# Setup steps placed in the engines' orders beside the first batch, vectors turned on TensorE, conditioning products in column tiles

**Trace summary.** The page is one execution under the profiler, slowest core; times in us unless marked ns, Lnnn a source line. Parts: engine busy times, 40 slices in busy tenths (PEclk is TensorE's granted clock), DMA queues, the critical chain, the costliest instruction groups (busy, mean ns, idle before and its releaser), DMA issues.

```text
span 1855.6 us, 37009 instructions
## 1 busy us (share of the span) xinstructions
PE 1794.4 (97%) x12232; PEld 1476.2 (80%) x12232; DVE 1381.2 (74%) x4929; ACT 1104.2 (60%) x3282; POOL 1331.7 (72%) x1117
## 2 busy tenths in 40 slices
PE   7799999999999999999999999999999999999878
PEld 5587888888888888888888888888888887887656
DVE  4213588877878787787878777788877787889993
ACT  0036577666566666666666666656666665667542
POOL 0044699977778787777878677787868778878781
PEclk9699999999999999999999999999999999999899
DMA  9400000000010000001000000100000010000000
GB/s 266 125 12 10 12 7 16 10 15 21 7 29 4 17 17 16 21 7 30 7 15 16 14 21 7 30 7 15 19 13 21 8 28 7 12 11 21 7 13 15
DMA packets 51203, 44.06 MB, mean 24 GB/s; under 512 B 17366, under 2 KB 47670, under 8 KB 50502
## 3 DMA queue, kind: packets, MB, share of 16 engines
q1 hardware_dynamic: 51014, 41.69, 8.1%
HBM read 37.38 MB, written 4.29 MB: 22 GB/s over the span
## 4 chain that ended last, share of the span: by engine, by line
PE 85%; DVE 11%; issue 1%; ACT 1%; DMA 1%; SPq 0%; ACTq 0%; DVEq 0%
PE bank L1082 73%; PE bank L1227 8%; PE bank L1157 2%; DVE work L1029 2%; DVE work L1036 1%; DVE work L1033 1%; DVE work L953 1%; DVE work L1021 1%; DVE work L1063 1%; PE bank L1312 1%; PE bank L1302 1%; DVE work L1066 1%; DVE work L981 0%; DMA w<-in_L_xcond_e_w_dram 0%; DMA out_dram<-res 0%
## 5 line engine op out<-in xcount | busy, mean ns | idle before, releaser
L645 POOL TENSOR_SCALAR work<-work 128x512 f32<-128x512 f32 x256 | 387.9, 1515 | 143.9 <-DVE work L1036 142.4
L1082 PE MATMUL bank<-work,w 128*128 128x256 f32 x1792 | 407.1, 381 | 0.0
L1082 PEld LDWEIGHTS bank<-work,w 128*128 128x128 f32 x1792 | 334.9, 191 | 44.4 <-issue 2.3
L649 POOL TENSOR_TENSOR work<-work 128x512 f32<-128x512 f32 x256 | 326.9, 1277 | 26.3 <-ACT work L812 4.9
L1082 PE MATMUL bank<-work 128*32 128x128 f32 (+6 forms) x4444 | 321.7, 345 | 9.2 <-ACT work L812 3.2
L812 ACT ACTIVATE work<-bank,nmc 128x256 f32<-128x256 f32 x512 | 218.7, 491 | 90.2 <-DVE work L1029 63.1
L1082 PEld LDWEIGHTS bank<-work 128*32 128x32 f32 (+3 forms) x4444 | 204.5, 136 | 74.1 <-issue 54.1
L1082 PE MATMUL bank<-work,wm 128*128 128x256 f32 x1024 | 241.9, 381 | 1.4 <-ACT work L766 1.2
L1227 PEld LDWEIGHTS bank<-ident,work 128*128 128x128 f32 x1536 | 179.9, 141 | 77.4 <-issue 38.8
L1227 PE MATMUL bank<-ident,work 128*128 128x128 f32 x1536 | 229.8, 277 | 11.5 <-POOL work L649 5.7
L1021 DVE MAX8 work<-bank 128x8 f32<-128x256 f32 x512 | 191.5, 415 | 61.2 <-PE bank L1082 61.1
(11 more groups left out here) (144 smaller groups left out, 2841.1 us busy)
## 6 DMA issues: line engine op xcount, KB each, us to landing
bias_row<-gate_rows SPq DMA_DIRECT2D x48, 128.0 KB, 2.9
gate_row<-gate_rows SPq DMA_DIRECT2D x48, 128.0 KB, 3.0
ctx_in<-in_ctx_dram SPq DMA_DIRECT2D x16, 256.0 KB, 3.5
w<-in_L_xcond_e_w_dram SPq DMA_DIRECT2D x6, 512.0 KB, 7.0
work<-in_L_xcond_e_w_dram SPq DMA_DIRECT2D x6, 512.0 KB, 8.7
work<-in_L_xcond_w_ada_dram SPq DMA_DIRECT2D x1, 2304.0 KB, 8.5
wm<-in_L_xcond_w_m_dram SPq DMA_DIRECT2D x1, 2048.0 KB, 11.2
res<-in_x_dram SPq DMA_DIRECT2D x16, 128.0 KB, 2.0
```

The costliest lines, as they stand in the source:

```text
L645: g.tensor_scalar(s2[:, k % 2, :], s2[:, k % 2, :], 0.5 * REPLACED, None, ALU.is_le).then_inc(mask_ready.sem, 1)
L649: g.tensor_tensor(e, e, s2[:, k % 2, :], ALU.mult).then_inc(p2_ready.sem, 1)
L1082: return nc.tensor.matmul(out_, lhsT, rhs, start=(k == 0), stop=(k == n - 1))
```

**Old kernel.**

- median of 3 runs: 1856.96 us (1855.84 to 1857.15)
- profiled execution: 1857.29 us, span of the core 1855.6 us, mean granted TensorE clock 0.986
- busy, share of the span: TensorE 97%, VectorE 74%, GpSimd 72%, ScalarE 60%

**Reference program.**

```python
# block 0: x, anchor = cond_1024, prototype_bank = ctx_1024
nx = layer_norm(x, ln_gamma, ln_beta)
weights = softmax((nx @ Wq) @ (bank @ Wk)^T * 256 ** -0.5)
evidence = weights @ (bank @ Wv)
combined = concat([nx, evidence, broadcast(anchor)])
router_probs = softmax(combined @ router_W + router_b)
h = silu(combined @ e_w1[e] + e_b1[e])                   # 3 experts, 768 -> 512
routed = sum_e router_probs[e] * (h @ e_w2[e] + e_b2[e])
g = sigmoid(silu(combined @ gate_w1 + gate_b1) @ gate_w2 + gate_b2)
x = x + g * (routed @ out_w + out_b)
# block 1: mod = cond_1024, context = ctx_1024, C = 256
m = silu(mod) @ w_ada + b_ada                            # 9 vectors of 256 a batch
x = x + g_msa * self_attn(ln(x) * (1 + sc_msa) + sh_msa) # windows of 128, shift 64, 16 heads
x = x + g_mca * topk_cross_attn(ln(x) * (1 + sc_mca) + sh_mca, context)   # top 16 of 256 keys
x = x + g_mlp * swiglu(ln(x) * (1 + sc_mlp) + sh_mlp)    # 256 -> 2 * 1024 -> 256
```

**Change tried.**

- Each engine's order gets an opening: a list that mixes the setup steps (names with `w_`) with the steps of batch 0 up to its first expert layers. `setup_done` is gone; each step waits for the load and the products that it reads, and a first use in a batch waits for the setup step that made it.
- Loads are issued in a new order, vectors first, then Wq and Wk, `x` and `ctx` of batch 0, Wv and so on; each group has its own semaphore. `x` 1 to 4 and `ctx` 1 stand among them. `wm1` and `wm2` hold temporary tiles, so their loads come last and wait.
- The vectors and `cond_1024` are loaded as 96 rows of 128 elements and turned by one transpose on TensorE.
- The conditioning products exchange operands: `cond_1024` is the stationary operand with 32 columns (both plain and through silu), and up to four such products fill column tiles of one bank; the result is turned back by transposes.
- ScalarE evicts part of the setup products. Setup steps use the four banks of the scores.
- All engines get further waits before a buffer is overwritten, in all batches.

```diff
...
+PE_OPENING = [
+    "w_vt w_tq w_tk ctxT@0 w_wqk nxT@0 w_tv kp@0 w_ev_0 w_ev_1",
+    "sc@0 w_ev_2 w_ev_3 PT@0 w_ev_4 w_ev_5 evT@0 w_ev_6 w_ev_7 w_an",
+    "w_ant w_rout w_eb2_0 w_eb2_1 H0@0 w_tw2_0 w_tw2_1 H1@0 w_tw2_2 w_tw2_3",
+    "w_w2_0 w_w2_1 w_w2_2 w_w2_3 w_tw2_4 w_tw2_5 w_w2_4 w_w2_5 lgT@0 Y0@0",
+    "H2@0 lg@0 H3@0 w_ada w_adat w_gate",
+]
+ACT_OPENING = [
+    "w_tq w_tk ctxT@0 w_tanh w_wqk nxT@0 w_tv kp@0 sc@0 PT@0",
+    "evT@0 H0@0 w_tw2_0 w_tw2_1 H1@0 w_tw2_2 w_tw2_3 w_tw2_4 w_tw2_5 lgT@0",
+    "H2@0",
+]
+DVE_OPENING = [
+    "st0@0 w_vt w_cond w_halves w_ev_0 w_ev_1 nm@0 w_ev_2 w_ev_3 p0@0",
+    "w_ev_4 w_ev_5 w_ev_6 w_ev_7 w_an w_ant w_rout w_eb2_0 w_eb2_1 w_w2_0",
+    "w_w2_1 w_w2_2 w_w2_3 w_w2_4 w_w2_5 w_rows lg@0 pr@0 mix@0 Y0@0",
+    "w_gate2 w_ada w_adat w_gate w_free",
+]
+POOL_OPENING = [
...
+PE_PLAN, ACT_PLAN, DVE_PLAN, POOL_PLAN, SP_PLAN = [plan for plan in ((PE_OPENING, PE_ORDER, PE_CLOSING), (ACT_OPENING, ACT_ORDER, ACT_CLOSING),
+    (DVE_OPENING, DVE_ORDER, DVE_CLOSING), (POOL_OPENING, POOL_ORDER, POOL_CLOSING), (SP_OPENING, SP_ORDER, SP_CLOSING))]
...
-def walk(order):
+def walk(plan):
+    opening, order, closing = plan
+    first, last = [[turn(item) for line in lines for item in line.split()] for lines in (opening, closing)]
+    special = set(first + last)
+    yield from first
     for i in range(FIRST, LAST):
         for slot in order:
             for item in slot.split():
                 name, lag = item.split("@")
-                if 0 <= i + int(lag) < B:
+                if 0 <= i + int(lag) < B and (name, i + int(lag)) not in special:
                     yield name, i + int(lag)
+    yield from last
+def turn(item):
+    name, _, b = item.partition("@")
+    return name, int(b or 0)
...
-        raw = carver()
...
+        raw = carver(LATE)
...
+        raw_q, raw_k = wm1[:, :, 6 * C:7 * C], wm1[:, :, 7 * C:8 * C]
...
@@ -472,63 +521,75 @@
         def row(v, n):
...
-            (gate_b2_all[:, 0, :], row(gate_b2, P)), (out_b_all[:, :], row(out_b, P)),
-            (bq1[:, :], col(b_qkv[0:C])), (bk1[:, :], col(b_qkv[C:2 * C])),
-            (bq2[:, :], col(b_q)), (bk2[:, :], col(b_kv[0:C])), (bm1[:, :], col(b_m1)),
-        ] + [(w1[:, 0:NC, e * RH:(e + 1) * RH], rows(e_w1[e, 0:C, :])) for e in range(E)]
-        SQUARE_LOADED, W2_LOADED, EVIDENCE_LOADED, ANCHOR_LOADED, ADA_LOADED, WEIGHTS_LOADED = [
-            16 * len(loads) for loads in (square_loads, w2_loads, evidence_loads, anchor_loads, ada_loads, weight_loads)]
-        SETUP = ([("tq", c) for c in range(NC)] + [("tk", c) for c in range(NC)] + [("tv", c) for c in range(NC)]
-                 + [("tw2", k) for k in range(6)] + [("wqk", c) for c in range(NC)] + [("w2", k) for k in range(6)]
-                 + [("ev", c, n) for c in range(NC) for n in range(0, W1_COLS, 512)]
-                 + [("eb2", e) for e in range(E)]
-                 + [("hid",), ("rout",), ("ada",)] + [("gate", s) for s in range(3)] + [("bias", s) for s in range(2)])
+        vectors = [ln_gamma, ln_beta, b_qkv[0:C], b_qkv[C:2 * C], b_q, b_kv[0:C], b_m1]
+        vectors += [e_b1[e] for e in range(E)] + [gate_b1]
+        vectors += [b_ada[3 * s * C:(3 * s + 2) * C] for s in range(3)]
+        vectors += [e_b2[e] for e in range(E)] + [b_qkv[2 * C:3 * C], b_kv[C:2 * C]]
+        vector_loads, at = [], 0
+        for vec in vectors:
+            n = vec.shape[0] // P
+            vector_loads.append((vec_rows[at:at + n, :], col(vec)))
+            at += n
+        vector_loads.append((vec_rows[at:at + NC * B, :], cond_1024.rearrange("b (c p) -> (b c) p", p=P)))
+        VECTOR_ROWS = at + NC * B
...
+            (query_key_loaded, [(raw_q, rows(Wq)), (raw_k, rows(Wk))]),
+            ("x", 0), ("ctx", 0),
+            (value_loaded, [(raw_v, rows(Wv))]),
+            (evidence_loaded, [(raw_ev[:, :, e * RH:(e + 1) * RH], rows(e_w1[e, C:2 * C, :])) for e in range(E)]
+             + [(raw_ev[:, :, GATE_COL:ROUT_COL], rows(gate_w1[C:2 * C, :])),
+                (raw_ev[:, :, ROUT_COL:W1_COLS], rows(router_W[C:2 * C, :]))]),
+            (w1_loaded, [(w1[:, 0:NC, e * RH:(e + 1) * RH], rows(e_w1[e, 0:C, :])) for e in range(E)]
+             + [(w1[:, 0:NC, GATE_COL:ROUT_COL], rows(gate_w1[0:C, :])),
+                (w1[:, 0:NC, ROUT_COL:W1_COLS], rows(router_W[0:C, :]))]),
+            (anchor_loaded, [(raw_an[:, :, e * RH:(e + 1) * RH], rows(e_w1[e, 2 * C:3 * C, :])) for e in range(E)]
+             + [(raw_an[:, :, GATE_COL:ROUT_COL], rows(gate_w1[2 * C:3 * C, :])),
+                (raw_an[:, :, ROUT_COL:W1_COLS], rows(router_W[2 * C:3 * C, :])),
+                (rout_b[0:E, :], router_b.rearrange("(e a) -> e a", a=1))]),
+            (out_w_loaded, [(raw_o, rows(out_w))]),
+            (gates_loaded, [(wg2[:, :, :], rows(gate_w2)), (gate_b2_all[:, 0, :], row(gate_b2, P)), (out_b_all[:, :], row(out_b, P))]),
+            (w2_loaded, [(w2[:, 4 * e:4 * e + 4, :], rows(e_w2[e])) for e in range(E)]),
+            ("x", 1),
+            ("ctx", 1),
+            (ada_loaded, [(raw_ada, rows(w_ada))]
+             + [(gate_bias[32 * s:32 * s + 32, :], row(b_ada[(3 * s + 2) * C:(3 * s + 3) * C], 32)) for s in range(3)]
+             + [(row_bias[32 * s:32 * s + 32, :], row(vec, 32)) for s, vec in enumerate((b_so, b_co, b_m2))]),
+            (wso_loaded, [(wso[:, :, :], rows(w_so))]), (wco_loaded, [(wco[:, :, :], rows(w_co))]),
+            (wqkv_loaded, [(wqkv[:, :, :], rows(w_qkv))]),
+            (cross_loaded, [(wq2[:, :, :], rows(w_q)), (wkv[:, :, :], rows(w_kv))]),
+            ("x", 2), ("x", 3), ("x", 4),
+            (wm1_loaded, [(wm1[:, :, :], rows(w_m1))]),
+            ("rows", 0),
+            (wm2_loaded, [(wm2[:, :, :], rows(w_m2))]),
+        ]
+        def loaded(signal_):
+            return signal_, 16 * sum(len(loads) for dst, loads in LOADS if dst is signal_)
+        SETUP = [name for name, b in walk(PE_PLAN) if name[0:2] == "w_"]
+        BY_ACT = [name for name, b in walk(ACT_PLAN) if name[0:2] == "w_" and name in SETUP]
+        BY_DVE = [name for name, b in walk(DVE_PLAN) if name[0:2] == "w_" and name in SETUP]
...
+        def setup_bank(name):
+            return S_BANKS[SETUP.index(name) % 4]
+        def written(name):
+            return setup_mm, SETUP.index(name) + 1
+        def evicted(name):
+            if name in BY_ACT:
+                return setup_act, BY_ACT.index(name) + 1
+            return setup_dve, BY_DVE.index(name) + 1
         block = ctx.enter_context(nc.Block())
         @block.sync
         def _(sp):
...
+                        load_ctx(loads)
+                    elif signal_ == "rows":
+                        sp.wait_ge(rows_ready, 1)
+                        for n in range(3):
+                            sp.dma_start(gate_rows[:, 2 * n:2 * n + 2, :], mrow[32 * n + B:32 * n + 2 * B, :, :]).then_inc(rows_stored, 16)
+                        sp.wait_ge(rows_stored, ROWS_STORED)
+                    else:
+                        if signal_ is wm1_loaded:
+                            sp.wait_ge(setup_mm, max(written(name)[1] for name in SETUP if name[0:5] == "w_w2_" or name == "w_wqk"))
+                        for dst, src in loads:
+                            sp.dma_start(dst, src).then_inc(signal_, 16)
+            for name, b in walk(SP_PLAN):
                 if name[0:4] == "bias":
                     load_bias(b, int(name[4]))
                 if name in ("gate1", "gate2"):
                     load_gate(b, int(name[4]))
                 if name == "gate3":
                     load_gate3(b)
-                if name == "ctx" and b:
...
-            g.memset(va2[:, :, :, D:2 * D], 0.0).then_inc(gaps_ready, 1)
-            for name, b in walk(POOL_ORDER):
+            for name, b in walk(POOL_PLAN):
+                if name == "w_gaps":
...
+                    if b or k:
+                        pool.wait_ge(dense_written, dense.at("PV1_0", b) if k else dense.at("PV1_1", b - 1))
                     pool.wait_ge(rs1_ready.sem, rs1_ready.at(b, k + 1))
                     g.tensor_copy(rrep1[:, :, :].rearrange("p t (h d) -> p t h d", h=HPT),
...
-            A(cond_tanh[:, :, :], cond_col[:, :, :], ACT.Tanh, scale=0.5).then_inc(cond_tanh_ready, 1)
-            act.wait_ge(setup_done, 1)
+            def setup_step(name):
+                if name == "w_tanh":
+                    act.wait_ge(*evicted("w_vt"))
+                    A(cond_tanh[:, :, :], cond_bc, ACT.Tanh, scale=0.5).then_inc(cond_tanh_ready, 1)
+                    return
+                bank = setup_bank(name)
+                act.wait_ge(*written(name))
+                if name in ("w_tq", "w_tk", "w_tv"):
+                    last = A({"w_tq": tq, "w_tk": tk, "w_tv": tv}[name], halves(bank[:, :]), ACT.Copy)
+                if name == "w_wqk":
+                    last = A(wqk[:, :, :], halves(bank[:, :]), ACT.Copy, scale=float(C) ** -0.5)
+                if name[0:5] == "w_tw2":
```

(218 more changed lines are left out.)

345 lines of the change are left out of this document (196 added, 149 removed).

**Outcome.** Run time went down by 1.3%.

The changed kernel takes 1831.64 us (1830.83 to 1831.86) against 1856.68 us before, 25 us less: ratio 0.9865, 95% interval 0.9848 to 0.9882. Its profiled span is 1829.8 us, TensorE's mean clock 0.994. TensorE is still busy for 97% of the span.

The account below looks back on a forecast made before the run. The prediction took TensorE to bound the kernel, its start being a chain of matmuls broken by a few waits. Its terms, -11 - 6 - 10 - 8 + 2 = -33 us, gave 1824 us, range 1805 to 1842 us.

Parts of the forecast that it names:

- TensorE bounds the start: Start of the kernel: TensorE's matmuls form most of the chain of waits; savings ahead of 100 us should come off the end.
- Conditioning products, 11 us of work saved: Setup on TensorE: narrow products of 22.7 us and some 2 us of smaller groups give way to an estimated 14 us.
- clock, 8 us given back in the setup: Setup, clock 0.54 from 50 us and little more until 70 us: denser work takes 8 us back.
- Clock in batch 0's front: Batch 0's front, 76.36 to 94.50 us: clock 0.67, matmuls worth 8.5 us at full clock; part of 10 us saved.
- VectorE's closing run: End of setup: VectorE's run from 70.13 to 76.36 us leaves the chain of waits, saving 6 us.
- batch 0's waits: Batch 0's front of 18.1 us: waits are covered when placed between setup steps; part of 10 us saved.
- The load order delays TensorE to 15 us: Start: Wq and Wk come behind 20 vector loads, 9 to 10 us later; charged 2 us, given an existing 12.57 us wait.
- The repeated waits: Every batch: the added waits should already be met and cost nothing.
- The other side that I named: All 16 batches: buffer waits hold ScalarE or GpSimd back, costing TensorE 64 us, ending near 1888 us; chance of slower 0.04.

**Why the prediction was right, and where it was off.**

The forecast was 1824 us (1805 to 1842), faster; measured were 1831.6 us against 1856.7 us before. Direction and place were right: the gain is made at the start, and nearly all of it is kept. That the forecast for work and clock came out (23 us forecast, 23.5 us measured) is luck: one cost was counted twice, and others were left out or too small. The main cause, shown: the changed kernel gives TensorE batch 0's work to do beside the setup, on top of a setup that is 15 us shorter. With all setup steps put back ahead of batch 0, and batch 0 in its regular order, the kernel took 1846.7 us, so the placement beside the setup is worth 15 of the 25 us and the shorter setup 10. At the first matmul of batch 0's q1 (its queries of self attention), up to which the gain is made, it is 13.3 us and 14.0 us. The shorter setup is above all less clock loss (15.0 to 3.8 us up to q1) and less work (107.4 to 102.0 us); the placement takes away idle time (29.2 to 22.8 us), work (to 97.4 us) and clock loss (to 1.5 us). The barrier, ScalarE's evictions and the order of the loads were not undone one by one.

- **TensorE bounds the start, so that time saved there comes off the end.** Right in the changed kernel: its first q1 matmul is 27.3 us earlier and its span 25.8 us shorter. Not right for the kernel before taken by itself: with column tiles put into it alone, it took 1855.9 us, 2 us less than the kernel before measured beside it (0.9987), as TensorE then waited 9.1 us for the last weights until 64.4 us. Before, the slow narrow products filled the time in which the loads ran. What bounded the setup was both, the matmuls and, close behind, the loads. The column tiles pay only where other work waits to fill that time: undone in the changed kernel they cost 11 us.
- **Conditioning products, 11 us of work saved, and clock, 8 us given back in the setup.** These two count one thing twice. The products taken away were priced by their busy time, 25 us, but they ran from about 46 to 68 us at a mean clock of 0.62, and 8.4 us of their time was the clock loss that the second term gives back again. At full clock they are worth some 16.6 us. The new ones were priced too high, at 14 us: side by side in column tiles 24 recorded matmuls took 3.8 us, 0.16 us each, and by my estimate from such groups all new ones took some 10 us, of which 1.5 us is clock loss. So the products gave some 8 us of work and the two terms together some 15 us, not 19. Up to the first q1 matmul TensorE's work at full clock fell by 10.0 us; the rest lies in matmuls that the change does not touch (24 transposes took 390 ns each before and 272 ns after, at a recorded clock of 1.00 both times).
- **Clock in batch 0's front, about 4 us.** Measured before from batch 0's first step to q1: 6.4 us, and 8.5 us in the setup. In all the clock loss fell by 13.5 us, the largest of the three terms. With the narrow products put back into the changed kernel, the clock fell from 1.00 to 0.50 while TensorE ran them without a pause, clock loss rose from 1.5 to 8.4 us, and the kernel lost 11 us.
- **Idle time: 6 us of VectorE's closing run, some 5 us of batch 0's waits, less 2 us for the start, 9 us in all.** This term was mis-sized: TensorE's idle time ahead of q1 fell by only 3.8 us, from 26.6 to 22.8 us. The wait for VectorE's last setup step (6.3 us) is gone, and batch 0's softmax costs 1.3 instead of 2.8 us, but waits of the front remain (2.4 us behind ScalarE's evictions, where 3.9 us were lost before) and others came or grew: 10.9 us for the vectors and for Wq and Wk at the start instead of 9.8 us for the first weights before, 1.1 and 1.9 us for evictions between the column-tiled products and their transposes, 2.2 us with nothing named instead of 0.5 us. Covering a wait needs ready work at that moment, and I had given the opening's order full credit.
- **The load order delays TensorE to 15 us.** That was too late: it starts with the transpose of the vectors at 8.66 us and with Wk at 11.24 us. I had priced 20 issues at 0.51 us, the price of other loads; loads of rows were issued in 0.25 to 0.36 us. With the vectors loaded by element again, Wk was reached at 18.09 us and the kernel took 1841.3 us, 10 us more.
- **The repeated waits cost nothing.** In keeping with the trace, as the regular iterations keep their length: from the first to the last q1 matmul it is 1530.2 us before and 1531.4 us after. At 1.2 us over 15 batches there is little room for a cost of them; they were not taken out by themselves. The other side that I named, 4 us a batch, did not come.

The terms measured, -10.0, -13.5 and -3.8, make 27.3 us at q1, of which 25.8 us are left in the profiled span. The forecast had 23 us for work and clock, where 23.5 us came, from parts that were wrong in opposite directions; of its 9 us or so of idle time 3.8 us came, and that is most of what it was off.

The parts do not add up, and that is the point of the case. Undoing the column tiles of three conditioning products costs 11 us, undoing the row loads 10 us, undoing the placement 15 us, 36 us in all where 25 us were gained; column tiles alone gave 2 us. (By ratio to the kernel before as timed beside each run the three are 9, 9 and 16 us, which is still more than 25.) For the column tiles it is shown that they need the other parts: alone they lay bare a wait for the loads. My reading for the rest, not tested one by one, is that early loads matter when TensorE has nothing else to do, and that the placement gives it something to do.

Putting all setup steps first and keeping for batch 0 the order that was made for mixing with them gave 1859.3 us, 13 us worse than with batch 0's regular order. An order tuned for filling gaps is bad where nothing fills them.

**What to carry to other kernels.**

Before removing work from a stage, ask what ends second there: the kernel before hid a 9 us wait for loads in the very time that its slow matmuls took. If that wait is for loads, look at what stands ahead of them in the queue; here it was vectors loaded by element. Shorten a setup, order its loads by first use and give the engine the first batch's work beside it in one go, as a part tried alone may show little (column tiles: 2 us). And time an operation at both clocks: in this case products with 16 moving columns cost their own time, and what followed them ran at half the clock for a few us. Busy time at a low clock and the clock loss are one cost, to be counted once.

**What was unexpected of the hardware.**

- The clock fell to 0.50 (1.2 GHz) while TensorE was busy without a pause in the records: before from about 51 us to 67 us, and with the narrow products put back into the changed kernel from about 43 us and again from 88 us. Each time it fell in a row of 16-column matmuls with a 128x128 weight load for each (20 in 2 us at clock 1.00, 11 in 2 us at 0.50). That not only pauses go with a drop is what the two runs show; whether the narrow moving operand or the share of weight loads counts was not separated. The Trainium skill, TensorE: Matmul & The Clock Gate, Part 1: The HAM clock gate, ties the clock to how busy TensorE has recently been. The trace does not agree if busy is meant as in the profile, which has TensorE busy for 2.00 of every 2.00 us there.
- Near the start matmuls of one form took two lengths at one recorded clock. The 8 matmuls on `wm` from about 14 us took 391 ns each in the changed kernel, but 634 ns with the narrow products put back and 651 ns with the setup first, all at a recorded clock of 1.00; with the narrow products put back, the edit begins more than 20 us behind them. 634 ns and 379 ns are also what column-tiled gate products took at a clock of 0.50 and of 1.00. With the setup first, 24 matmuls of 512 columns from 21 us on took 707 ns against 595 ns, too. These two groups make 4.0 us of the 4.6 us by which the work at full clock differs between setup first and the changed kernel, so much of it may be low clock that the records do not show.
- In the changed kernel the clock also fell for a few us (0.50 from 84 to 86 us), behind some 2 us of waiting and with the column-tiled gate products.
- SyncE's time to issue a load depends on its form: 0.25 to 0.36 us for one vector as rows, 0.43 us for a matrix, 0.45 us and up for one vector by element, with three of them taking 2.42 us. In the kernel before one vector by element took 5.38 us behind large weight loads.
